# ScalarE copies all five units of transposed probabilities in an attention kernel

**Profiler page.** The page is one execution under the profiler, slowest core; times in us unless marked ns, Lnnn a source line. Parts: engine busy times, 40 slices in busy tenths (PEclk is TensorE's granted clock), DMA queues, the critical chain, the costliest instruction groups (busy, mean ns, idle before and its releaser), DMA issues.

```text
span 1165.8 us, 21866 instructions
## 1 busy us (share of the span) xinstructions
PE 1105.7 (95%) x7284; PEld 906.6 (78%) x7284; DVE 908.2 (78%) x2667; ACT 623.9 (54%) x1733; POOL 740.0 (63%) x951
## 2 busy tenths in 40 slices
PE   5896999999998999999999899999999899999997
PEld 4755788888797788888788678888888678888876
DVE  4767888888676888878776888788867787888855
ACT  3554655555454655555535555655545466555542
POOL 2406977887432978787631887787723598877841
PEclk9998999999999999999999999999999999999998
DMA  9660000000101000000101000000010100000000
GB/s 286 179 194 1 1 1 1 1 1 1 37 10 64 2 1 2 1 1 1 37 1 37 37 2 1 2 1 2 1 37 28 47 1 1 1 1 2 1 1 37
DMA packets 22248, 30.96 MB, mean 27 GB/s; under 512 B 9302, under 2 KB 11094, under 8 KB 21498
## 3 DMA queue, kind: packets, MB, share of 16 engines
q1 hardware_dynamic: 19770, 24.85, 6.7%
q10 hardware_dynamic: 2368, 4.72, 1.2%
HBM read 22.23 MB, written 4.19 MB: 23 GB/s over the span
## 4 chain that ended last, share of the span: by engine, by line
PE 79%; DVE 7%; POOL 7%; ACT 3%; issue 2%; SPq 1%; DMA 1%; POOLq 0%; DVEq 0%
PE Y L983 15%; PE Y L957 12%; PE XZ L942 11%; PE Y L906 10%; PE XZ L922 6%; PE XZ L923 6%; PE XZ L921 5%; PE Y L675 4%; POOL prob L631 3%; PE XZ L675 2%; POOL qT_lo L542 2%; PE XZ L650 2%; POOL q_sums L537 2%; DVE xT_lo L1281 1%; ACT xT_hi L1037 1%
## 5 line engine op out<-in xcount | busy, mean ns | idle before, releaser
L1228 ACT ACTIVATE prob<-XZ,small 128x512 f32<-128x512 f32 (+3 forms) x512 | 266.3, 525 | 282.8 <-DVE small L1622 282.8
L631 POOL TENSOR_TENSOR prob<-prob,small 128x512 f32<-128x512 f32 (+3 forms) x512 | 360.7, 721 | 50.1 <-DVE small L1576 40.4
L1622 DVE CUSTOM_DVE_ANT_0 XZ<-XZ,mask 128x512 f32<-128x512 f32 (+3 forms) x512 | 247.9, 506 | 114.6 <-PE XZ L923 110.5
L537 POOL TENSOR_TENSOR q_sums<-q_sums,q_turned 64x512 f32<-64x512 f32 (+2 forms) x130 | 164.2, 1263 | 201.5 <-DVE q_turned L1564 200.1
L942 PE MATMUL XZ<-ident,prob 128*128 128x128 f32 x1280 | 196.3, 276 | 3.2 <-POOL prob L631 2.9
L921 PE MATMUL XZ<-kT_hi,qT_hi 128*128 128x512 f32 (+3 forms) x512 | 176.9, 345 | 12.7 <-ACT prob L1228 6.8
L542 POOL TENSOR_TENSOR qT_lo<-q_sums,qT_hi 128x512 fp32r<-128x512 f32 (+2 forms) x130 | 165.2, 1271 | 31.9 <-ACT qT_hi L1195 31.8
L942 PEld LDWEIGHTS XZ<-ident,prob 128*128 128x128 f32 x1280 | 149.5, 140 | 43.2 <-POOL prob L631 10.6
L922 PE MATMUL XZ<-kT_lo,qT_hi 128*128 128x512 f32 (+3 forms) x512 | 165.4, 323 | 0.0
L923 PE MATMUL XZ<-kT_hi,qT_lo 128*128 128x512 f32 (+3 forms) x512 | 165.2, 323 | 0.0
L957 PE MATMUL Y<-probT,ckv 128*64 128x384 f32 (+2 forms) x1280 | 152.3, 384 | 0.0
(11 more groups left out here) (220 smaller groups left out, 2162.0 us busy)
## 6 DMA issues: line engine op xcount, KB each, us to landing
wout_nat<-in_L_attn_w_out_dram SPq DMA_DIRECT2D x16, 512.0 KB, 5.0
out_dram<-x_sb SPq DMA_DIRECT2D x16, 256.0 KB, 2.0
x_next<-_attn_hidden_states_dram SPq DMA_DIRECT2D x12, 256.0 KB, 3.4
x_sb<-x_next SPq DMA_DIRECT2D x12, 256.0 KB, 2.3
wbase_nat<-in_L_ffn_W_base_dram ACTq DMA_DIRECT2D x1, 1024.0 KB, 5.7
x_sb<-_attn_hidden_states_dram ACTq DMA_DIRECT2D x4, 256.0 KB, 7.0
nope_a<-_L_attn_w_q_up_nope_dram ACTq DMA_DIRECT2D x1, 1024.0 KB, 5.4
rope_a<-_L_attn_w_q_up_rope_dram SPq DMA_DIRECT2D x1, 1024.0 KB, 8.0
```

What stands on the lines that cost most here:

```text
L537: nc.gpsimd.tensor_tensor(q, q, turned, ALU.add).then_inc(q_sum_set, 1)
L631: last = nc.gpsimd.tensor_tensor(prob[u % RING][:, c:c + w], prob[u % RING][:, c:c + w], inv_sum[:, u % RING, m:m + 1].broadcast_to([P, w] ...
L1228: last = nc.scalar.activation(prob[u % RING][:, c:c + w], score_ps[u % 2][:, c:c + w], ACT.Exp, bias=neg_max[:, u % RING, m:m + 1], scale= ...
L1622: last = nc.vector.tensor_tensor_reduce(bank, bank, mask[:, S - w:S], -1.0, HIGHEST, ALU.add, ALU.min, neg_max[:, u % RING, m:m + 1])
```

**Starting point.**

| | before |
|---|---|
| median of 3 runs | 1170.35 us (1168.88 to 1170.57) |
| profiled execution | 1167.57 us |
| its span | 1165.8 us |
| TensorE matmul busy | 1105.7 us (95%) |
| VectorE busy | 908.2 us (78%) |
| GpSimd busy | 740.0 us (63%) |
| ScalarE busy | 623.9 us (54%) |
| chain that ended last | TensorE 79%, VectorE 7%, GpSimd 7%, ScalarE 3% |

**Reference program.**

```python
scores = scores / jnp.sqrt(jnp.float32(DN + DR))
causal = jnp.tril(jnp.ones((s, s), dtype=bool))
scores = jnp.where(causal, scores, jnp.finfo(scores.dtype).min)
probs = jax.nn.softmax(scores, axis=-1)
out_lat = jnp.einsum('bhst,btr->bhsr', probs, c_kv)
...
out = jnp.einsum('bhsr,hdr->bhsd', out_lat, wuv)
return out.reshape(...) @ w_out
```

**Modification.** A table `BY_ACT` says for each of the 80 units of a batch (5 units times 16 pairs) whether ScalarE copies it. With `ACT_FIRST = 80` every entry is true, so VectorE makes no such copy any more. On ScalarE the copy of unit 2 stands, as before, behind oT's copy and the exponentials of slot 0, unit 0 behind those of slot 3, and unit 4 ahead of those of slot 2. The two copies that are new there stand behind the exponentials: unit 1 in slot 4, unit 3 in slot 1. TensorE's waits follow the table.

```diff
-ACT_COPIES = (1, 1, 2, 2, 3)
-DVE_COPIES = (0, 1, 1, 2, 2)
+ACT_FIRST = 80
+BY_ACT = tuple(w < ACT_FIRST or w % UNITS in ACT_BANKS for w in range(UNITS * PAIRS))
...
                 def bank_copies(b, g, v):
 
-                    pair = 16 * b + BODY_PAIRS * g + v // UNITS
-                    return 3 * pair + ACT_COPIES[v % UNITS], 2 * pair + DVE_COPIES[v % UNITS]
+                    done = BY_ACT[:BODY * g + v + 1]
+                    return b * sum(BY_ACT) + sum(done), b * (SLOTS - sum(BY_ACT)) + len(done) - sum(done)
...
                         by_act, by_dve = bank_copies(b, g, v - 2)
-                        if (v - 2) % UNITS in ACT_BANKS:
+                        if BY_ACT[BODY * g + v - 2]:
                             pe.wait_ge(probT_by_act, by_act)
...
-                        copies = known(g, u, T_LAG) and within(g, u, SLOTS - 1 + T_LAG) and v % UNITS in ACT_BANKS
+                        copies = known(g, u, T_LAG) and within(g, u, SLOTS - 1 + T_LAG) and BY_ACT[BODY * g + v]
...
-                        if known(g, u, T_LAG) and within(g, u, SLOTS - 1 + T_LAG) and v % UNITS not in ACT_BANKS:
+                        if known(g, u, T_LAG) and within(g, u, SLOTS - 1 + T_LAG) and not BY_ACT[BODY * g + v]:
                             copy_probT(dve, nc.vector, b, g, v)
```

**Forecast.** TensorE was taken to bound the middle of each batch's attention, leaving only the first pairs to gain: 0 to 1 us in each of four batches, about 1 in all, 1170.35 - 1 = 1169.4 us, 8 in 10 between 1166.0 and 1172.5.

**After the run.** New time over old: 1.0055, so slower.

The changed kernel took 1174.95 us (median of 8 runs, 1173.30 to 1179.87), the kernel before 1169.72 us in runs beside it (8 runs, 1168.53 to 1170.68). The ratio is 1.0055, with a 95% interval of 1.0038 to 1.0072: slower, by 5.2 us between the medians and 6.4 us between the means, to which the ratio belongs. The profiled execution took 1174.42 us, with a span of 1172.6 us.

A forecast was written before the change was run, and what follows sets the result against it.

The forecast's parts named there:

- the middle is free: Middle of a batch's attention: TensorE busy all 60.00 of 60 us, ScalarE only about 41, so a pair's period stays.
- The 86 and 76 us of moved work: Over 64 pairs: 86 us less work on VectorE (two 0.67 us copies a pair), 76 us more on ScalarE (two of 0.59).
- the delay through unit 1's copy: Slot 4, first pairs: ScalarE's copy pushes oT's next high part back up to 0.59 us; VectorE then turns the queries later.
- a gain from the lighter VectorE: First three or four pairs of each batch: VectorE 1.34 us a pair lighter brings maxima and reciprocals forward, shortening some waits.
- this netting: First pairs: earlier maxima against later oT give net 0 to 1 us gained in each of four batches, about 1 in all.
- The waits that the prediction hoped to shorten: First pairs: ScalarE waits 17.0 us for VectorE's maxima; TensorE waits 2.5 us for GpSimd and 1.2 us for exponentials.
- the 2.5 us for GpSimd: First pairs: TensorE waits 2.5 us for GpSimd's scaled probabilities; some can go, but nearly full GpSimd keeps most of it.
- the change can act only in the first pairs of a batch: Any effect falls in the first three or four pairs of each batch, where TensorE still has gaps.
- The other side: New copies delay high parts of q and oT, then GpSimd's low parts and scores: about 1174 us; slower by over 0.2%: 0.17.

**Why the prediction was wrong.**

The forecast was 1169.4 us, no change, with slower at a chance of 0.17. The changed kernel took 1174.95 us against 1169.72 us.

**The main cause** is where ScalarE's two new copies stand in its order, in the few pairs of each batch in which TensorE has gaps. Two things wait for ScalarE there: VectorE, which makes the low part of oT (the attention's output for a pair) out of ScalarE's high part, and TensorE, whose product with `ckv` needs the copies of all five units. The two new copies stand behind exponentials. There the copy of unit 1 delays oT's high part by 0.48 us (121.89 to 122.36 us in the trace) and the copy of unit 3 delays the copy of unit 4. The first two products with `ckv` of a batch are then 12.54 us apart instead of 11.57, the next two 12.55 instead of 12.42, and the last pair takes 10.67 us instead of 10.35: 1.42 us in the first batch, 5.6 us in the four. With the same five copies on ScalarE, but the two new ones ahead of the exponentials, the kernel took 1168.53 us against 1168.75 us of the kernel before, and those stretches 11.60, 12.36 and 10.36 us. This shows that order is the cause, and neither ScalarE's 60.6 us of added work nor VectorE's lighter load.

**Right: the middle is free.** The prediction had TensorE full in the middle and the pairs' period unchanged. It is 13.49 us in every kernel here, and with only the middle pairs' copies moved the time was 1168.80 us against 1168.75 us. The 86 and 76 us of moved work in the prediction are the copies' durations added up; the busy time of VectorE and ScalarE moved by 64.3 and 60.6 us, as records that follow each other overlap.

**Right in mechanism, wrong in the sum: oT's high part.** The prediction named the delay through unit 1's copy, up to 0.59 us, and VectorE's wait for oT. Then it set a gain from the lighter VectorE against it and called the net 0 to 1 us gained a batch, which over four batches is 0 to 4 us and was entered as 1. In the first stretch nothing was gained. VectorE lost its 0.67 us copies, and its wait for oT's high part grew from 0.28 to 0.81 us; so the delay went through the query rotation to the next maxima and exponentials in full. With unit 1's copy alone on ScalarE the stretch grew by 0.50 us. The step that failed is this netting: an engine that waits in its own order for the delayed result can't pay the delay back with time it saved ahead of that wait. The Trainium skill (TensorE: Matmul & The Clock Gate, Architectural detail) says that VectorE's and ScalarE's queues are strictly first in, first out; the traces agree, as the maxima stayed behind oT's low part and the query rotation, in the same order, in every kernel.

**No gain from the lighter VectorE.** With both new copies on ScalarE but ahead of the exponentials, VectorE is as light and nothing is delayed; the first two stretches then took 11.60 + 12.36 = 23.96 us against 23.99 before, so its relief was worth less than 0.1 us a batch. The waits that the prediction hoped to shorten did not depend on it: the 2.5 us for GpSimd were waits of TensorE's weight loads, beside 0.9 us of its matmuls, and in the kernel before the chain of waits runs through GpSimd from 125.36 to 135.12 us, behind a query rotation that itself stands behind oT's low part.

**Missing from the sum: the copies as a chain.** The prediction said of the middle that the new copies follow transposes already done and lie on no path, and for the first pairs it had no term for them. But there the copies of units 3 and 4, with the high part of q between them, became one queue on ScalarE; the copy of unit 4 started at 128.24 instead of 127.28 us, half of that from unit 3's copy, and the product waited 0.42 us. Before, VectorE made unit 3's copy (at 126.04 us) beside ScalarE's work. With unit 3's copy alone on ScalarE the first stretch grew by 0.49 us. Of this 0.30 us came back in the next stretch, where TensorE, being late, no longer had to wait for GpSimd: 0.19 us a batch was left, and the kernel took 1167.75 us against 1168.75 us, no loss clear of the noise. With both copies moved none of it came back (12.55 us), as TensorE began the output products of that stretch 0.2 us later (136.38 us, right behind oT's low part) and the third product waited 0.18 us for the copies again.

**Missing from the sum: the last pair.** The prediction said that the change can act only in the first pairs of a batch. The last pair lost 0.32 us: no query work is left there, and the transposes of unit 3 wait 0.33 us for the bank of unit 1, whose copy stands behind the last exponentials. With unit 1 back on VectorE the pair took 10.35 us again.

**The other side** was put at about 1174 us, by delayed high parts of q and oT costing about 1 us a batch at its start through GpSimd's low parts and the next scores. That size was close (1.1 us a batch at the start). The path told was there in part: with unit 3's copy alone moved, GpSimd waited 0.19 us for q's high part and was 0.20 us later up to the third pair's transposes. But in the changed kernel the products with `ckv` were held up by other ways, through VectorE's order to the exponentials and through the copies to the product, and the last pair's 0.32 us was no part of the path told.

**What to carry to other kernels.**

When work moves to an engine that has idle time, look at which instruction stands behind the new one in that engine's order and who waits for that one, in the stretches where the bounding engine still has gaps; the busy share says nothing of it. Put the new work in the wait it can fill: here ScalarE waited 2.45 us for maxima ahead of one set of exponentials; unit 3's copy was free in that wait and cost 0.48 us behind those exponentials. The Trainium skill (Perfetto Trace Analysis, Optimization Strategy) advises to take the gaps of the bounding engine stretch by stretch and to find what blocks each; all of this loss lay in such gaps, 1.42 us in a first batch of which the 11 pair periods in the middle, 148 of the 194 us from its first product with `ckv` to its last, lost nothing.

**What was not expected of the hardware.**

ScalarE's record of a 128x512 copy out of PSUM shows 0.59 us, but the next instruction's record begins 0.48 us after it (121.88 and 122.36 us); VectorE's shows 0.67 us, and the next begins 0.59 us later (120.88 and 121.47 us, before). The delays that each added copy caused were 0.48 us, so spacing and not duration is the price in a full queue. The Trainium skill (ScalarE: Activation LUTs, What ACT_TABLE_LOAD costs) has back-to-back activations overlap by about 0.093 us; here it was 0.59 - 0.48 = 0.11 us, slightly more.

TensorE's granted clock falls in some of the steps between two batches, and not in the same ones in each kernel's profile. In the profile of the kernel after this was so once where the kernel before had full clock. The windows view after, then before:

```profile
372.00:380.00 8.00, 6.00 (x21) 4.47 (x21) 5.92 (x16) 2.44 (x6) 4.27 (x4) 0.79 0.35 131
```

```profile
372.00:380.00 8.00, 6.71 (x35) 5.15 (x35) 6.92 (x17) 3.54 (x10) 5.49 (x5) 1.00 0.35 131
```

In single microseconds of the first window (374 to 376 us) it is 0.50, the lower of its two levels, 1.2 GHz; a 128x512 matmul's record there shows 0.63 us instead of 0.40. TensorE had just been idle for 1.26 us behind VectorE (L906 behind L1321), but it was idle as long at the same place before the change, where the clock did not fall. Why it falls in some executions only stays open. From the last product of the first batch to the first of the second it took 79.84 us after the change and 78.79 before. The same distance was between 78.77 and 80.84 us across the batches of the kernel with the copies ahead, whose time was that of before. So a spread of this size appears without the change's cost, while the distances between products within a batch repeat to 0.05 us. Whether the later start of each batch makes such a fall more likely was not tried: three of eight runs after the change lie above 1178 us, at a mean clock of 0.984 to 0.985, and the highest of the 31 runs of before made beside the experiments is 1172.52 us.
